# Swapped PSUM banks in attention, a rearranged expert stage and a program without loops, in a language-model layer on one core

**Profiler page.** One profiled execution on the slowest core, in us unless ns is written; L12 is line 12 of the kernel. 1 busy time (PEld: TensorE's weight loads), 2 busy tenths in 40 slices (PEclk: granted clock), 3 DMA queues, 4 the chain that ended last, 5 costly groups with the idle time before them and its releaser, 6 DMA issues.

```text
span 2937.0 us, 60711 instructions
## 1 busy us (share of the span) xinstructions
PE 2710.4 (92%) x18414; PEld 1983.1 (68%) x18414; DVE 1603.2 (55%) x3002; ACT 1105.1 (38%) x2141; POOL 1373.4 (47%) x1058
## 2 busy tenths in 40 slices
PE   5999999998799999999979999999988999999997
PEld 5885555694788565578578756657757875565874
DVE  4576777252647666625165667752426566675342
ACT  2214555424222455532421255552332224555232
POOL 5233555626333455653623355564462425556355
PEclk9999999999999999999999999999999999999999
DMA  4142221257533222125744321212673432111367
GB/s 152 67 154 78 57 52 31 88 159 218 178 103 132 65 56 55 29 94 177 227 150 136 121 50 47 51 43 89 196 231 118 149 114 56 43 47 39 104 207 231
DMA packets 195658, 322.74 MB, mean 110 GB/s; under 512 B 20624, under 2 KB 104592, under 8 KB 194896
## 3 DMA queue, kind: packets, MB, share of 16 engines
q1 hardware_dynamic: 172560, 245.49, 28.0%
q0 software_dynamic: 22848, 74.21, 8.1%
HBM read 209.51 MB, written 110.10 MB: 109 GB/s over the span
## 4 chain that ended last, share of the span: by engine, by line
PE 77%; issue 7%; DVE 6%; POOL 3%; ACT 3%; DMA 3%; DVEq 0%; ACTq 0%; POOLq 0%; SPq 0%
PE ps L1177 15%; PE ps L1324 12%; PE ps L1196 10%; PE ps L1237 10%; PE ps L1256 10%; PE ps L1265 5%; PE ps L1354 3%; PE ps L1161 3%; PE ps L1367 3%; PE ps L1201 2%; PE ps L1109 2%; PE ps L1130 2%; ACT work L751 2%; DMA x_hi<-z_dram 1%; PE ps L1275 1%
## 5 line engine op out<-in xcount | busy, mean ns | idle before, releaser
L969 DVE TENSOR_REDUCE mx<-ps 128x1 f32<-128x512 f32 (+3 forms) x1216 | 741.0, 653 | 375.6 <-PE ps L1201 237.9
L751 ACT ACTIVATE work<-ps 128x512 f32<-128x512 f32 (+3 forms) x1536 | 657.0, 497 | 599.5 <-PE ps L1237 512.4
L1237 PE MATMUL ps<-ring,kst 98*128 98x512 f32 (+3 forms) x1536 | 526.1, 385 | 14.2 <-ACT work L751 11.7
L1196 PE MATMUL ps<-kst,ring 96*128 96x512 f32 (+3 forms) x1536 | 497.4, 372 | 9.2 <-DVE mx L969 8.6
L1177 PE MATMUL ps<-x_hi,ring 128*128 128x512 f32 x1280 | 401.9, 395 | 0.0
L1237 PEld LDWEIGHTS ps<-ring,kst 98*128 98x128 f32 x1536 | 276.3, 191 | 159.7 <-ACT work L751 89.2
L569 POOL TENSOR_SCALAR_AFFINE_SELECT work<-work 128x512 f32<-128x512 f32 x256 | 161.7, 634 | 429.0 <-ACT work L751 429.0
L1196 PEld LDWEIGHTS ps<-kst,ring 96*128 96x128 f32 x1536 | 278.3, 191 | 108.8 <-DVE mx L969 36.8
L1256 PE MATMUL ps<-work,vg 128*32 128x512 f32 (+3 forms) x3072 | 300.5, 509 | 50.6 <-POOL work L569 26.3
L579 POOL TENSOR_TENSOR trig<-trig,work 128x1024 f32<-128x1024 f32 x128 | 301.9, 2377 | 14.2 <-ACT work L751 14.2
L1324 PE MATMUL ps<-ring,x_hi 128*128 128x256 f32 x1536 | 284.8, 285 | 2.5 <-DVE h L1041 2.5
(11 more groups left out here) (127 smaller groups left out, 4123.0 us busy)
## 6 DMA issues: line engine op xcount, KB each, us to landing
raw<-chunks_dram SPq DMA_DIRECT2D x118, 512.0 KB, 3.7
ring<-qk_dram SPq DMA_DIRECT2D x192, 256.0 KB, 4.1
qk_dram<-r_hi SPq DMA_DIRECT2D x80, 256.0 KB, 2.0
qk_dram<-attn SPq DMA_DIRECT2D x80, 256.0 KB, 2.7
y_dram<-x_hi SPq DMA_DIRECT2D x32, 512.0 KB, 3.3
y_dram<-x_lo SPq DMA_DIRECT2D x32, 512.0 KB, 6.0
x_hi<-z_dram SPq DMA_DIRECT2D x16, 1024.0 KB, 7.7
out_dram<-h SPq DMA_DIRECT2D x32, 512.0 KB, 5.6
```

The source lines that it names most:

```text
L751: act.activation(work[:, n % 3, j, 0:w], ps[:, S_BANKS[(GQ * n + j) % 3], 0:w], ACT.Exp, scale=SCALE).then_inc(e_set, 1)
L969: v.tensor_reduce(out=mx[:, 1 - u, j:j + heads, qt, kh], in_=bank[:, 0:heads * w].rearrange("p (j n) -> p j n", j=heads), axis=AX_X, op=AL ...
L1196: last = mm_(bank[:, w * j:w * j + w], ring[0:96, 4 * (1 - u) + j0 + j, P * qt:P * qt + P], kst[0:96, 1 - u, H * kh:H * kh + w], start=Tru ...
L1237: mm_(ps[:, S_BANKS[(GQ * n + j) % 3], 0:w], kst[0:98, u, P * kt:P * kt + P], ring[0:98, 4 * u + j, q0:q0 + w], start=True, stop=True).the ...
```

**Timings so far.**

| | before |
|---|---|
| median of 3 runs | 2947.07 us (2943.89 to 2947.53) |
| profiled execution | 2938.71 us, its span 2937.0 us |
| TensorE matmul busy | 2710.4 us (92%) |
| TensorE weight load | 1983.1 us (68%) |
| VectorE / ScalarE / GpSimd busy | 1603.2 / 1105.1 / 1373.4 us |
| mean granted TensorE clock | 0.975 of full |
| instruction fetch by two queues | 2.00 MB and 1.05 MB |
| instructions | 60711 |

**Task.**

```python
# B, S, D = 4, 1024, 1024; 32 query heads, 8 key/value heads of 32; 16 experts, 64 -> 256 -> 64
h = weight[x]
for A, Bm, m in three_loras:                       # rank 128
    h = h + 2.0 * (A[x * m] @ Bm)
n = layernorm(h)
q, k, v = rope(n @ Wq.T), rope(n @ Wk.T), n @ Wv.T
attn = softmax(causal(q @ k.T / sqrt(32)))         # 4 query heads share a key head
h = h + (attn @ v) @ Wo.T
t = layernorm(h)[:, perm].reshape(-1, 16, 64)      # one slice of 64 for each expert
t = gelu(einsum('bhd,hdm->bhm', t, up))
t = einsum('bhm,hmd->bhd', t, down).reshape(-1, 1024)[:, argsort(perm)]
h = h + t
```

**Patch.**

1. `weighted` writes bank 4 and `sums` bank 5 in the first half of each head, and the other way round in the second. The first product of a half waits for the first transpose of the sums of the half before, and the first sum waits for the multiplication of the half before.
2. The LoRA rows of the next sequence's first four tiles are gathered ahead of the expert gathers, not at steps 8 to 11.
3. The last layernorm tile of the output stage is transposed and split at expert step 2, not at step 1; ScalarE waits for the last output tile after its first Gelu, not before it; in the last layernorm tile mean and variance are taken ahead of the low part of the tile before.
4. Two of the final tiles are transposed inside the expert steps, not three.
5. One-element activations of Sqrt, Exp and Gelu are put at the start of the stages that use the function.
6. Every loop of all five engines is written out.

```diff
+A_BANKS = [(4, 5), (5, 4)]
...
-            with pool.Fori(0, B) as b:                 # so on each engine, and for each inner loop
+            for b in range(B):
...
# SyncE: store_rows(t) for t in range(2), not 3, ahead of z_cols(1)
...
# GpSimd
-                gate(y_out[0], (b + 1) * 128)
                 gate(idx_cp, b + 2)
+                for t in range(4):
+                    lora_rows(t)
+                gate(y_out[0], (b + 1) * 128)
                 for x in range(2):
                     for hh in range(8 * x, 8 * x + 8):
                         gather(0, hh)
...
-                    if 8 <= st < 12:
-                        lora_rows(st - 8)
...
# ScalarE
+            def table(func, k):
+                gate(warmed, k + 1)
+                act.activation(warm[:, 0:1], ones[0:1, 0:1], func).then_inc(warmed, 1)
...
-                gate(op_ps, (b + 1) * NOUT)
+                table(ACT.Gelu, b * 3 + 2)
                 for st in range(NST):
...
-                    if st == 1:
-                        stream_hi(ln, T - 1, 4 + 2 * ((T - 1) % 2))
                     for e in range(2):
...
+                    if st == 0:
+                        gate(op_ps, (b + 1) * NOUT)
                     if st < 2:
                         wide_hi(C_U + 2 + st)
+                    if st == 2:
+                        stream_hi(ln, T - 1, 4 + 2 * ((T - 1) % 2))
...
# VectorE
+            dve.sem_inc(o_rd, 3)
...
-                        v.transpose(rden[:].rearrange("p c i -> p (c i)"), ps[:, 5, :]).then_inc(o_rd, 1)
+                        v.transpose(rden[:].rearrange("p c i -> p (c i)"), ps[:, A_BANKS[qh][1], :]).then_inc(o_rd, 1)
...
-                        v.tensor_tensor(attn[:, qh, :], ps[:, 4, :], rden[:].rearrange("p c i -> p (c i)"), ALU.mult).then_inc(o_nm, 1)
+                        v.tensor_tensor(attn[:, qh, :], ps[:, A_BANKS[qh][0], :], rden[:].rearrange("p c i -> p (c i)"), ALU.mult).then_inc(o_nm, 1)
...
+                    tile_mean(ln, t)
+                    tile_var(ln, t)
                     if t == T - 1:
                         stream_lo(ln, t - 1, 4 + 2 * ((t - 1) % 2))
-                    tile_mean(ln, t)
-                    tile_var(ln, t)
...
-                    if 12 <= st < 15:
-                        add_final(st - 12)
+                    if 13 <= st < 15:
+                        add_final(st - 13)
...
# TensorE
                     if kt == 0:
-                        pe.wait_ge(o_nm, gi * 2 + qh + 1)
+                        pe.wait_ge(o_rd, (gi * 2 + qh) * 3 + 1)
...
-                def sums(n):
+                def sums(g, n):
...
+                    if n in (0, SUM_FIRST):
+                        pe.wait_ge(o_nm, (b * NKV + g) * 2 + qh + 1)
...
-                    if st == 1:
+                    if st == 2:
                         turn_stream(b * 2 + 1, T - 1, 4 + 2 * ((T - 1) % 2), 2, y[:, (T - 1) % 2, :])
-                    if st >= 13:
-                        final(st - 13)
+                    if st >= 14:
+                        final(st - 14)
```

More of the change, by code:

```diff
@@ L185, in program @@
         mx = sb("mx", [P, 2, GQ, T, 2])
+        warm = sb("warm", [1, 4])
         negm = sb("negm", [P, 2, 2, MROWS])
@@ L316, in program @@
         stored = [sem(f"stored{x}") for x in range(4)]
+        warmed = sem("warmed")
         gate_pool = sem("gate_pool")
@@ L371, in _ @@
                         sp.dma_start(dst, src).then_inc(trig_in, 16)
-            with sp.Fori(0, B) as b:
+            for b in range(B):
                 for c in range(C_M, 10):
@@ L420, in _ @@
                 group(0, 0, kind="first")
-                with sp.Fori(0, 2) as gg:
+                for gg in range(2):
                     group(gg * 2 + 1, 1)
@@ L433, in _ @@
                     sp.dma_start(dst, src).then_inc(trig_in, 16)
-                with sp.Fori(0, 3) as n:
+                for n in range(3):
                     for u in range(2):
@@ L471, in _ @@
                     load_chunk(b + 1, c, c % 2)
-                for t in range(3):
+                for t in range(2):
                     store_rows(t)
@@ L476, in _ @@
                 z_cols(1)
-                for t in range(3, T):
+                for t in range(2, T):
                     store_rows(t)
@@ L530, in _ @@
                 first_lo(0, c)
-            with pool.Fori(0, B) as b:
+            for b in range(B):
                 for t in range(T):
@@ L552, in rotated_lo @@
                     pool.tensor_tensor(r_lo[:, hf, :], r_cos[:, hf, :], f32(r_hi[:, hf, :]), ALU.subtract).then_inc(p_lo, 1)
-                with pool.Fori(0, MT // 2 - 1) as mm:
+                for mm in range(MT // 2 - 1):
                     for u in range(2):
@@ L614, in _ @@
                 group(0, 0, first=True)
-                with pool.Fori(0, 3) as gg:
+                for gg in range(3):
                     group(gg * 2 + 1, 1)
@@ L668, in _ @@
             act.sem_inc(gel_set, 2)
+            act.sem_inc(warmed, 1)
             def gate(s, value):
@@ L695, in lora_hi @@
                 act.activation(a_t[t % 2][:, 0, :], ps[:, t % 2, 0:3 * R], ACT.Copy).then_inc(at_hi, 1)
+            def table(func, k):
+                gate(warmed, k + 1)
+                act.activation(warm[:, 0:1], ones[0:1, 0:1], func).then_inc(warmed, 1)
+            act.wait_ge(consts, 7)
             for c in range(C_V):
@@ L702, in _ @@
                 first_hi(0, c)
-            with act.Fori(0, B) as b:
+            for b in range(B):
                 ln = b * 2
+                table(ACT.Sqrt, b * 3)
                 for t in range(1, T):
@@ L721, in _ @@
                 first_hi(b, C_M + 1)
+                table(ACT.Exp, b * 3 + 1)
                 def rotated_hi(m, hf):
@@ L726, in rotated_hi @@
                     act.activation(r_hi[:, hf, :], r_cos[:, hf, :], ACT.Copy).then_inc(p_hi, 1)
-                with act.Fori(0, MT // 2 - 1) as mm:
+                for mm in range(MT // 2 - 1):
                     for u in range(2):
@@ L765, in _ @@
                 group(0, first=True)
-                with act.Fori(0, 3) as gg:
+                for gg in range(3):
                     group(gg * 2 + 1)
@@ L916, in _ @@
                 lora_lo(0, t)
-            with dve.Fori(0, B) as b:
+            for b in range(B):
                 lora_lo(b, 2)
@@ L989, in normalise_attn @@
                         gate(o_lo, k + 1)
-                        v.transpose(rden[:].rearrange("p c i -> p (c i)"), ps[:, 5, :]).then_inc(o_rd, 1)
+                        v.transpose(rden[:].rearrange("p c i -> p (c i)"), ps[:, A_BANKS[qh][1], :]).then_inc(o_rd, 1)
                     if step == 1:
-                        gate(o_rd, k * 3 + 1)
+                        gate(o_rd, k * 3 + 1 + 3)
                         v.reciprocal(rcol[:], rden[:, :, 0:1]).then_inc(o_rd, 1)
                     if step == 2:
-                        gate(o_rd, k * 3 + 2)
+                        gate(o_rd, k * 3 + 2 + 3)
                         v.transpose(rden[:], rcol[:].to_broadcast([P, H // HD, HD])).then_inc(o_rd, 1)
                     if step == 3:
-                        gate(o_rd, k * 3 + 3)
-                        v.tensor_tensor(attn[:, qh, :], ps[:, 4, :], rden[:].rearrange("p c i -> p (c i)"), ALU.mult).then_inc(o_nm, 1)
+                        gate(o_rd, k * 3 + 3 + 3)
+                        v.tensor_tensor(attn[:, qh, :], ps[:, A_BANKS[qh][0], :], rden[:].rearrange("p c i -> p (c i)"), ALU.mult).then_inc(o_nm, 1)
                 gate(trig_in, (b + 1) * 32)
-                with dve.Fori(0, 2) as mm:
+                for mm in range(2):
                     for u in range(2):
@@ L1027, in _ @@
                 group(0, 0, kind="first")
-                with dve.Fori(0, 3) as gg:
+                for gg in range(3):
                     group(gg * 2 + 1, 1)
@@ L1078, in _ @@
                     downward_out(st)
-                    if st == 0:
+                    if st == 1:
                         stream_lo(b * 2 + 1, T - 1, 4 + 2 * ((T - 1) % 2))
-                    if 12 <= st < 15:
-                        add_final(st - 12)
+                    if 13 <= st < 15:
+                        add_final(st - 13)
                     if st >= 14:
                         lora_lo(b + 1, st - 14)
-                for t in range(3, T):
+                for t in range(2, T):
                     add_final(t)
@@ L1137, in _ @@
             embed(0, 1)
-            with pe.Fori(0, B) as b:
+            for b in range(B):
                 pe.wait_ge(f_set, b * T + 1)
@@ L1207, in maximum @@
                         nc.tensor.transpose(bank[0:MROWS, 0:P], negm[:, u if x else 1 - u, x, :], ident[:]).then_inc(m_ps, 1)
-                with pe.Fori(0, 2) as mm:
+                for mm in range(2):
                     for u in range(2):
@@ L1255, in weighted @@
                     for j in range(GQ):
```

(14 more changed lines are left out.)

**Effect.** Run time went down by 2.7%.

The changed kernel took 2865.05 us (median of 4 runs, 2864.03 to 2868.18) against 2945.48 us for the kernel before in the same comparison: a ratio of 0.9732, 95% interval 0.9715 to 0.9749, or 80.4 us less. The profiled execution took 2864.28 us, its span is 2862.6 us. That span is 74.4 us shorter than the one before (2937.0 us).

A forecast was written before the change was run, and what follows sets the result against it. TensorE's array was taken as the bound, busy 2710.4 of 2937.0 us, leaving 226.6 us idle. Terms 20 + 24 + 11 + 8 = 63 us off 2947 gave 2884 us, between 2858 and 2920 us.

The forecast's parts named there:

- the term of attention: Attention, first product of a half: its 24 waits for the multiplication by the reciprocals, 23.9 us, end earlier; 20 us counted.
- the term of the clock: Expert matmuls behind the 3.72 and 5.99 us gaps: shorter gaps return about 2 us a sequence of lowered clock, 8 us.
- The term of the experts: Expert stage, 50.2 us of waiting for Gelu: 6 us of the 12 a sequence come off, 24 us.
- The reason given for the late gap: Expert step 15, 5.99 us gap: it hangs on late GpSimd work, from which eight gathers move to where GpSimd idles.
- One reason given for the start: Expert start, gaps of 3.72 and 2.11 us: they lose the Gelu's table ahead of them.
- The term of the loops: Outer loop's turns: three "issue" gaps of 18.3 us go, embedding rows are awaited instead; 11 us gained.
- The way to a slower kernel: Each of 32 heads stalls some 4 us fetching the written-out program: 128 us, ending at 3012 us; chance of slower 0.06.

**Why the prediction was right, and where a step missed.**

The prediction said 2884 us, 63 us less, as a sum of 20 us in attention, 24 us in the experts, 11 us at the turns of the outer loop and 8 us from the clock. 2865.05 us was measured, 80.4 us less, inside its range of 2858 to 2920 us but close to the lower end. The direction and the places were right; the term of attention was far too small, and the term of the clock somewhat too large.

**The main cause is the swap of the two PSUM banks.** The first product of each half of a head no longer waits until VectorE has multiplied the half before. With the swap alone the kernel before took 2908.74 against 2942.55 us, 33.8 us less; with the swap alone taken out of the changed kernel it took 2903.67 us, 38.6 us more. That is the largest part of the 80.4 us; the rearranged expert stage alone gave 27.9 us and the loops written out alone 11.7 us. Attention became 33.6 us shorter over the four sequences with everything changed, and 32.7 us with the swap alone.

**The term of attention was mis-sized: 20 us forecast, 34 to 39 us measured.** The step that failed is "24 times, 23.9 us in all, the first product of a half waited for the multiplication". It waited 48 times, for 38.0 us. The other 24, some 0.6 us each, were booked to a GpSimd mask, which ended 0.11 us after the multiplication and which that product did not need. With only the loops written out the same 24 waits appeared as "issue" (13.4 us) and the kernel's attention stage was no shorter; with only the swap they vanished, and the mask row fell from 26.3 to 12.2 us. The number of halves would have raised the question: 8 heads of 2 halves in 4 sequences are 64 places with the same wait, and only 24 were counted. Of the other 40, 24 waited under another name, and 16, in the first and the last head of each sequence, did not wait for the multiplication. That a little of the gain would go to other waits was not seen: the sums found their bank free. Of the 38.0 us of waits 33.6 us became shorter attention, as its matmul busy time rose by 4.3 us (1225.9 to 1230.2 us), and why it rose is open.

**The term of the experts, 24 us forecast, was about right:** TensorE's wait for the Gelu, which is what the term was about, fell from 50.2 to 27.9 us, 22.3 us less. The stages became 31.6 us shorter in the whole change; of the rest 4.4 us are transposes of one final tile a sequence that moved out of the stage, mostly to the turns, which is no gain, and 5.0 us belong to the clock. The rearranged stage alone gave 27.9 us. The reason given for the late gap was right as well, and weighed more than was thought. Eight row gathers on GpSimd, about 1.26 us each with their issue (10 us), stood ahead of the low part of a weight chunk; that part released the next load, ScalarE waited for the load, and the next Gelu stood behind ScalarE. With these gathers alone put back the changed kernel took 2884.99 us, 19.9 us more (17.7 us more than a kernel run beside it that lacked only the small activations), and the gap at the late steps was 10.30 us in one sequence where it had been 3.93 us. The gaps at the start fell from 3.72 and 2.11 us to one of 2.63 us, and that was worth little alone: with the gathers late, the wait for the Gelu came to 49.5 us against 50.2 us in the kernel before, and the stages were only 7.0 us shorter in sum, 4.4 us of them the tile that moved. What was gained at the start was waited for at the end. What is left of the late gap is a chunk's load of 8.46 us, issued 4 us behind two larger loads.

**One reason given for the start was wrong.** The prediction had the Gelu's table leave the path. It stayed: the small activation put in to fetch it follows the last square root, and from the end of that root to the first Gelu it took 1.42 us with it and 1.32 us without. Leaving out all twelve such activations changed the time from 2865.05 to 2867.33 us, within the runs' spread. The Trainium skill, "ScalarE: Activation LUTs", section "What ACT_TABLE_LOAD costs", gives about 1283 ns for the load and about 1380 ns of drain at a switch of sets. The trace has the load at 1.28 us, which agrees, and no drain of that size: without the small activation the square root ended 0.02 us before the load, and the Gelu began 0.02 us after it. No run tells apart what shortened the start; the last square root waited 1.91 us for its variance before and 0.77 us in the changed kernel, where mean and variance were taken earlier, and the last tile's high part was no longer ahead of the second step.

**The term of the loops, 11 us, was right.** Written out alone they gave 11.7 us, all at the turns: 12.7 us less there, while attention and the experts were 3.6 and 2.1 us longer in the profiled runs. In the whole change the turns were 8.0 us shorter, as one final tile had moved into each, some 3.3 us in all. The gaps of up to 6.5 us ahead of the first row transposes went; there TensorE now waits 0.56 us, and then 2.26 us for the embedding rows, where it had waited 5.78 and 3.23 us. Inside attention the written-out program gave nothing.

**The term of the clock was too large: 8 us forecast, 5 us found.** It was counted on the first products of the experts, and their busy time fell from 147.6 to 142.6 us; the mean granted clock of the whole execution rose from 0.975 to 0.981 of full. The gap of the late steps shrank without closing: in the second sequence the eight matmuls behind it took 3.52 us where they had taken 3.78 us, against about 2.1 us at full clock, and those behind the first gap 2.84 us in place of 3.65 us. In the sum over the kernel these 5 us cannot be seen (matmul busy time fell by 1.1 us), as attention took 4.3 us more.

**The way to a slower kernel did not come about.** A written-out program stalling for its instructions in each head was priced at 128 us. The two instruction queues moved 3.22 MB in place of 3.05 MB. With the loops written out and nothing else, attention was 3.6 us longer over the 32 heads of the four sequences, 0.1 us a head where 4 us had been priced.

**What to carry to other kernels.**

Where a wait for several semaphores is read from a row, count the places at which the program has that wait; if the row has fewer, look for the rest under whatever ended last near it. Some may not wait at all, as 16 of 64 here. A buffer that one engine drains while another wants to refill it may be swapped with a neighbour that is free sooner: here one swap of two PSUM banks was worth over 1% without an instruction less. On a queue that works in order, put what is needed later where the queue idles, since even short work delays all that is released behind it, across three engines in this case.

**What the runs showed of the hardware.**

A turn of the outer loop cost TensorE a gap of up to 6.5 us. Written out, the three later turns were 12.0 us shorter in all, 4 us each, as part of the gap went to other waits. The inner loops of attention cost nothing that the trace shows (1301.2 us with them, 1304.8 us without), and no wait for instructions shows in the program without loops. It ran 50452 instructions against 60711; nearly all of the difference is register arithmetic and branches of the loops, and matmuls, 18414, are the same.

In the windows behind two gaps the granted clock was near half of full, which is 1.2 of 2.4 GHz: 0.57 in the kernel before behind a gap of 3.72 us, and again 0.57 in the changed kernel behind a gap of 3.93 us. The rows of the windows (us, busy time and instructions of TensorE, its weight loads, VectorE, ScalarE and GpSimd, then granted clock, DMA share, GB/s), first of the kernel before:

```profile
1382.00:1386.00 4.00, 4.00 (x12) 2.49 (x14) 0.00 (x0) 1.67 (x2) 2.15 (x1) 0.57 1.11 368
```

then of the changed kernel:

```profile
1417.00:1421.00 4.00, 4.00 (x12) 2.51 (x14) 0.00 (x0) 2.97 (x4) 0.82 (x1) 0.57 0.16 62
1421.00:1425.00 4.00, 4.00 (x28) 2.16 (x26) 2.17 (x3) 1.33 (x3) 0.99 (x1) 1.00 0.00 0
```

The array stood busy through the first of the latter two windows at this clock and had full speed in the next. An indirect gather on GpSimd is shown with about 0.96 us. From issue to landing it took longer; three gathers of expert columns in the changed kernel, at 1395 to 1420 us, took 3.7 us in the median (out, in, engine, operation, count, us to landing):

```profile
x_lo<-y_dram,pu POOLq DMA_INDIRECT x3, 3.7
```

The Trainium skill, "Perfetto Trace Analysis", section "DMA Instruction — SWDGE (GPSIMD)", says that such an instruction ends in the profile when its descriptors have been made and not when the data have moved. The 0.96 us beside 3.7 us agree with that. With the row gathers late, it was the time on GpSimd's queue, 1.26 us each, that delayed the low part behind them: it started 0.02 us after the last of them had ended there (1418.97 and 1418.99 us).
